# A decoder layer's cross-attention rounds: TensorE's side steps split in halves, norms one round later, router logits from y2's product

### What does this kernel compute?

```python
x = layernorm(x + self_attention(x))            # one head of 128: softmax(q k^T / sqrt(8)) v, then Wo
x = layernorm(x + cross_attention(x, ctx))      # 16 heads of 8, 256 queries x 512 keys
logits = einsum('sbh,eh->sbe', x, router_w)     # 8 experts
e = argmax(logits)                              # one expert for each token
x = layernorm(x + down[e] @ (silu(gate[e] @ x) * (up[e] @ x)))   # inner width 352
```

### Which lines change?

- Six steps of TensorE (k2, qk1, s1, v2, p1T, y1) are split into two halves that stand in two neighbouring chunks; the bank is signalled full after the second. All steps get new chunks, and VectorE a new order.
- nq and nk are made one round later, of squares that the round before left. GpSimd makes the squares of a round only when the shift of s1 is there.
- x2T is gone. The layernorm has no gain or bias, so its logits are rstd (y - mean) W. A positive factor does not change the choice, and y W = aT (Wo Wr) + x1 Wr + bo Wr. So y2's product gets 8 more columns (Wo Wr), a small product of x1T with the router is added into them, and VectorE subtracts mean times the column sums of Wr. Wo Wr, the column sums and bo Wr are made once, at the end of the opening.
- Wo, its transpose and the router's weights come in a transfer of their own.

```diff
-SLOTS = {0: (("q2", "Y"), ("k2", "X")), 1: (("qk1", "Y"), ("T0", "X"), ("T1", "Y")), 2: (("aT", "X"), ("worst", "Y")),
-         3: (("s1", "Y"), ("v2", "X")), 5: (("v1", "Y"), ("p1T", "X")), 7: (("y2", "Y"),), 8: (("y1", "X"),), 10: (("x2T", "X"),),
-         11: (("nq", "Y"),), 12: (("lg", "X"),), 13: (("nk", "Y"),), 14: (("ct", "X"),), 15: (("x1T", "Y"),)}
+HALVES = ("k2", "qk1", "s1", "v2", "p1T", "y1")
+SLOTS = {0: (("k2", "X"), ("q2", "Y")), 1: (("k2", "X"), ("qk1", "Y"), ("T0", "X"), ("T1", "Y")), 2: (("qk1", "Y"), ("aT", "X"), ("worst", "Y")),
+         3: (("nk", "X"),), 4: (("nq", "X"), ("s1", "Y")), 5: (("v2", "X"), ("s1", "Y")), 6: (("v2", "X"),), 7: (("v1", "Y"),), 8: (("p1T", "X"),), 9: (("p1T", "X"),),
+         10: (("y2", "Y"),), 11: (("y1", "X"),), 12: (("y1", "X"),), 14: (("ct", "X"),), 15: (("x1T", "Y"),)}
...
-EXP_BEFORE = {"qk1": 2, "s1": 4}
-DVE_ORDER = ("outputs1", "early", "T0", "T1", "aT", "worst", "q2", "k2", "s1", "v2", "attended", "v1", "p1T", "y2", "y2_statistics", "y1", "x2", "outputs0",
-             "x2T", "y1_statistics", "nq", "lg", "x1", "nk", "ct", "x1T")
+EXP_BEFORE = {"qk1": 3, "s1": 6}
+DVE_ORDER = ("outputs1", "early", "T0", "T1", "aT", "worst", "q2", "k2", "nk", "nq", "s1", "v2", "attended", "v1", "p1T", "outputs0", "y2", "y2_statistics", "lg", "y1",
+             "y1_statistics", "x2", "x1", "x1T", "ct")
...
         sp.wait_ge(xb_ready, 1)
         load_rows(1)
         move_k(-1, 0)
+        sp.dma_start(*w["late_load"]).then_inc(w["late_in"], 16)
...
             elif name == "nk":
-                pe.wait_ge(sk_ready, i + 2)
+                pe.wait_ge(heads_ready, 1)
+                pe.wait_ge(sk_ready, i + 1)
                 last = mm(bank[:], w["heads"][:], sk[:])
             elif name == "y2":
                 pe.wait_ge(aT_ready, i)
                 for n in range(QT):
-                    last = mm(bank[:, n * D:(n + 1) * D], aT[:, n * P:(n + 1) * P], w["wo2"][:])
-            elif name == "x2T":
-                pe.wait_ge(x2_ready, i)
-                for n in range(QT):
-                    last = turn(bank[:, n * P:(n + 1) * P], x2s[:, n, 0:D], w["ident"])
+                    at_ = n * (D + NE)
+                    mm(bank[:, at_:at_ + D + NE], aT[:, n * P:(n + 1) * P], w["wo2_and_router"], True, False)
+                    last = mm(bank[:, at_ + D:at_ + D + NE], x1T_of(i - 1)[:, n * P:(n + 1) * P], w["router"], False, True)
...
-            last.then_inc(filled[bank_of[name, i]], 1)
+            if second:
+                last.then_inc(filled[bank_of[name, i]], 1)
...
         for name, i, _ in OPENING:
             step(name, i, i % 2)
+        pe.wait_ge(bo2_ready, 1)
+        pe.wait_ge(w["late_in"], 16)
+        mm_whole(psO[:, 0, 0:NE], w["wo2T"], w["router"])
+        mm_whole(psO[:, 0, NE:2 * NE], w["route_consts"]["ones"], w["router"])
+        mm_whole(psO[:, 0, 2 * NE:3 * NE], bo2_cols[:], w["router"]).then_inc(router_done, 1)
         pe.wait_ge(vaug_cleared, 2)
         scores(0, 0, 0)
+        pe.wait_ge(router_taken, 1)
...
             elif name == "y2":
-                V.tensor_tensor(t2[:], bank[:, 0:QT * D].rearrange("p (t d) -> p t d", t=QT), x1b_of(i - 1), ALU.add).then_inc(t2_ready, 1)
+                V.tensor_tensor(t2[:], bank[:, :, 0:D], x1b_of(i - 1), ALU.add).then_inc(t2_ready, 1)
+                V.tensor_tensor(raw_logits[:], bank[:, :, D:D + NE], router_sums[:, 1:2].broadcast_to([P, QT, NE]), ALU.add).then_inc(raw_ready, 1)
...
                 if name == "lg":
-                    choose(V, link, r, w["route_consts"], bank[:, 0:NE * QT].rearrange("p (t e) -> p t e", t=QT)).then_inc(chosen_ready, 1)
-                    dve.sem_inc(taken[bank_of[name, i]], 1)
+                    dve.wait_ge(mv2_ready, i)
+                    for n in range(QT):
+                        last = V.scalar_tensor_tensor(logits[:, n], router_sums[:, 0], mv2[:, n, 0:1], raw_logits[:, n], ALU.mult, ALU.add)
+                    link(last)
+                    choose(V, link, r, w["route_consts"], logits[:]).then_inc(chosen_ready, 1)
...
             if "k2" in steps:
+                if "s1" in steps:
+                    pool.wait_ge(shift_ready, i + 3)
                 square_of_q(i)
                 square_of_k(i)
```

More of the change, by code:

```diff
@@ L25 @@
 CH = 16
-END = ("y2", "x2T", "lg", "ct")
-PROJ = ("q2", "k2", "v2", "nq", "nk")
+END = ("y2", "lg", "ct")
+PROJ = ("q2", "k2", "v2")
+NORMS = ("nq", "nk")
 SELF = ("qk1", "v1", "s1", "p1T", "y1", "x1T")
 TURN = ("T0", "T1", "aT")
-SLOTS = {0: (("q2", "Y"), ("k2", "X")), 1: (("qk1", "Y"), ("T0", "X"), ("T1", "Y")), 2: (("aT", "X"), ("worst", "Y")),
-         3: (("s1", "Y"), ("v2", "X")), 5: (("v1", "Y"), ("p1T", "X")), 7: (("y2", "Y"),), 8: (("y1", "X"),), 10: (("x2T", "X"),),
-         11: (("nq", "Y"),), 12: (("lg", "X"),), 13: (("nk", "Y"),), 14: (("ct", "X"),), 15: (("x1T", "Y"),)}
@@ L41 @@
-ORDER = tuple(s for n in range(CH) for s in SLOTS.get(n, ()))
-SLOT = {step: n for n, steps in SLOTS.items() for step, _ in steps}
+HALVES = ("k2", "qk1", "s1", "v2", "p1T", "y1")
+SLOTS = {0: (("k2", "X"), ("q2", "Y")), 1: (("k2", "X"), ("qk1", "Y"), ("T0", "X"), ("T1", "Y")), 2: (("qk1", "Y"), ("aT", "X"), ("worst", "Y")),
+         3: (("nk", "X"),), 4: (("nq", "X"), ("s1", "Y")), 5: (("v2", "X"), ("s1", "Y")), 6: (("v2", "X"),), 7: (("v1", "Y"),), 8: (("p1T", "X"),), 9: (("p1T", "X"),),
+         10: (("y2", "Y"),), 11: (("y1", "X"),), 12: (("y1", "X"),), 14: (("ct", "X"),), 15: (("x1T", "Y"),)}
@@ L44 @@
+ORDER = tuple(dict.fromkeys(s for n in range(CH) for s in SLOTS.get(n, ())))
 OPENING = (("qk1", -2, "Y"), ("k2", -1, "X"), ("s1", -2, "Y"), ("v2", -1, "X"), ("qk1", -1, "Z"), ("p1T", -2, "X"), ("v1", -2, "Y"),
            ("y1", -2, "X"), ("s1", -1, "Y"), ("x1T", -2, "X"), ("q2", -1, "X"), ("p1T", -1, "X"), ("v1", -1, "Y"), ("y1", -1, "X"),
-           ("nk", -1, "Y"), ("nq", -1, "X"), ("x1T", -1, "Y"))
+           ("x1T", -1, "Y"))
 DVE_OPENING = (("k2", -1), ("s1", -2), ("v2", -1), ("p1T", -2), ("v1", -2), ("y1", -2), ("y1_statistics", -2), ("s1", -1), ("x1", -2),
-               ("x1T", -2), ("q2", -1), ("p1T", -1), ("v1", -1), ("y1", -1), ("y1_statistics", -1), ("nk", -1), ("nq", -1), ("x1", -1), ("x1T", -1))
@@ L49 @@
-EXP_BEFORE = {"qk1": 2, "s1": 4}
-DVE_ORDER = ("outputs1", "early", "T0", "T1", "aT", "worst", "q2", "k2", "s1", "v2", "attended", "v1", "p1T", "y2", "y2_statistics", "y1", "x2", "outputs0",
-             "x2T", "y1_statistics", "nq", "lg", "x1", "nk", "ct", "x1T")
+               ("x1T", -2), ("q2", -1), ("p1T", -1), ("v1", -1), ("y1", -1), ("y1_statistics", -1), ("x1", -1), ("x1T", -1))
+EXP_BEFORE = {"qk1": 3, "s1": 6}
+DVE_ORDER = ("outputs1", "early", "T0", "T1", "aT", "worst", "q2", "k2", "nk", "nq", "s1", "v2", "attended", "v1", "p1T", "outputs0", "y2", "y2_statistics", "lg", "y1",
+             "y1_statistics", "x2", "x1", "x1T", "ct")
@@ L54, in parts @@
 def parts(i, B):
-    return ((END if 1 <= i <= B else ()) + (PROJ if 0 <= i + 1 < B else ()) + (SELF if 0 <= i + 2 < B else ())
+    return ((END if 1 <= i <= B else ()) + (PROJ if 0 <= i + 1 < B else ()) + (NORMS if 0 <= i < B else ()) + (SELF if 0 <= i + 2 < B else ())
             + (("early",) if i == B - 1 else ()) + (TURN if i == B else ()) + (("worst",) if i == B else ())
@@ L274, in attention @@
     x2s = sb("x2s", [P, QT, D + 4])
-    x2T = sb("x2T", [P, S])
     half = sb("half", [P, QT])
@@ L278, in attention @@
     NE = w["next_slot"].shape[1]
+    bo2_cols = sb("bo2_cols", [P, P])
+    router_sums = sb("router_sums", [P, 2, NE])
+    raw_logits = sb("raw_logits", [P, QT, NE])
+    logits = sb("logits", [P, QT, NE])
     r = routing_buffers(sb, QT, NE)
@@ L314, in attention @@
     o_out, att_in, aT_ready = sem("outputs_out"), sem("outputs_in"), sem("aT_ready")
+    bo2_ready, router_done, router_taken, raw_ready = sem("bo2_cols_ready"), sem("router_done"), sem("router_taken"), sem("raw_logits_ready")
     bv_ready, wvo_done, wvo_ready = sem("bv_cols_ready"), sem("wvo_done"), sem("wvo_ready")
@@ L440, in turn_columns, with step @@
             return mm_columns(out_, l, ident)
-        def step(name, i, p):
+        def step(name, i, p, half=None):
             beside_scores = 0 <= i < B
+            first, second = half != 1, half != 0
+            halves = range(2)[slice(None) if half is None else slice(half, half + 1)]
             mm = mm_columns if beside_scores else mm_whole
@@ L447, in step @@
             fill = at[name, i]
-            if fill > 1:
+            if first and fill > 1:
                 pe.wait_ge(taken[bank_of[name, i]], fill - 1)
             if name == "qk1":
-                pe.wait_ge(xT_in[i % 2], 16 * ((i + 2) // 2 + 1))
-                mm(bank[:, 0:S], w["wq1"], xTb[:, i % 2])
-                last = mm(bank[:, S:2 * S], w["wk1"], xTb[:, i % 2])
+                if first:
+                    pe.wait_ge(xT_in[i % 2], 16 * ((i + 2) // 2 + 1))
+                for n in halves:
```

(91 more changed lines are left out.)

### What did one profiled run look like?

How to read it: one execution, slowest core, us unless ns; L and a number is a source line. 1 busy time by engine, 2 the same in 40 slices (tenths; PEclk the granted TensorE clock), 3 DMA queues, 4 the chain that set the end, 5 groups by cost and what they waited for, 6 DMA issues and landing times.

```text
span 296.4 us, 10412 instructions
## 1 busy us (share of the span) xinstructions
PE 251.3 (85%) x4102; PEld 165.0 (56%) x4102; DVE 174.4 (59%) x546; ACT 169.8 (57%) x250; POOL 120.6 (41%) x163
## 2 busy tenths in 40 slices
PE   0946599999999999999999998988632999999960
PEld 0635256467667667657657654525221478877850
DVE  0553452457857857857857767655545166777661
ACT  2220257977977967977877868896320245454520
POOL 9423350250264254254254154200212027676674
PEclk9995589999999999999999999999955599999996
DMA  7094419659759649659849649241460123000000
GB/s 222 23 129 92 125 50 134 179 191 149 203 177 164 206 163 188 199 164 163 226 136 188 162 147 165 68 136 31 112 130 23 47 64 95 22 15 25 28 18 6
DMA packets 33988, 35.31 MB, mean 119 GB/s; under 512 B 3969, under 2 KB 29316, under 8 KB 33936
## 3 DMA queue, kind: packets, MB, share of 16 engines
q1 hardware_dynamic: 30696, 30.56, 44.6%
q0 software_dynamic: 1248, 2.14, 2.9%
q10 hardware_dynamic: 1992, 1.90, 2.4%
HBM read 17.13 MB, written 9.52 MB: 90 GB/s over the span
## 4 chain that ended last, share of the span: by engine, by line
PE 57%; issue 13%; POOL 9%; DMA 9%; DVE 6%; ACT 3%; ACTq 1%; POOLq 1%; SPq 1%; DVEq 0%
PE psO L431 17%; PE psS L431 16%; PE psX L431 11%; PE psY L431 9%; POOL out L1424 7%; ACT p L598 2%; DMA slots<-x2s,slot 2%; DMA xTb<-xT 2%; DMA outputs_and_sums<-oS 2%; DMA oT<-outputs_and_sums 2%; PE psG L1316 1%; DMA qst<-q_parts 1%; DVE rden L757 1%; PE psU L1316 1%; DMA q_parts<-qsplit 1%
## 5 line engine op out<-in xcount | busy, mean ns | idle before, releaser
L598 ACT ACTIVATE p<-psS 128x1024 f32<-128x1024 f32 x128 | 127.2, 1024 | 46.9 <-PE psS L431 45.9
L431 PE MATMUL psO<-p,vaug 128*32 128x256 f32 x1024 | 80.3, 383 | 3.0 <-ACT p L598 1.8
L431 PE MATMUL psS<-qst,kst 128*32 128x512 bf16 x1024 | 80.0, 383 | 0.5 <-DMA qst<-q_parts 0.5
L431 PEld LDWEIGHTS psS<-qst,kst 128*32 128x32 bf16 x1024 | 31.4, 97 | 23.2 <-issue 1.3
L431 PEld LDWEIGHTS psO<-p,vaug 128*32 128x32 f32 x1024 | 29.4, 110 | 25.9 <-ACT p L598 13.1
L1424 POOL DMA_INDIRECT out<-y,xs x23 | 23.9, 1039 | 5.4 <-issue 5.4
L882 POOL DMA_INDIRECT slots<-x2s,slot x16 | 16.3, 1018 | 23.6 <-DVE slot L122 20.3
L1286 DVE TENSOR_TENSOR hid<-silu,psU 128x352 f32<-128x352 f32 x23 | 12.0, 521 | 21.2 <-ACT silu L1390 21.2
L1390 ACT ACTIVATE silu<-psG 128x352 f32<-128x352 f32 x23 | 10.7, 464 | 21.0 <-PE psU L1316 21.0
L1420 POOL TENSOR_TENSOR rstd<-ve,half 128x1 f32<-128x1 f32 x23 | 13.0, 567 | 23.5 <-DVE ve L1303 23.1
L1316 PE MATMUL psYs<-down_sb,hidT 128*128 x138 | 19.4, 276 | 1.3 <-ACT hidT L1397 1.3
(11 more groups left out here) (183 smaller groups left out, 425.9 us busy)
## 6 DMA issues: line engine op xcount, KB each, us to landing
kst<-ksplit SPq DMA_DIRECT2D x64, 128.0 KB, 4.4
outputs_and_sums<-oS SPq DMA_DIRECT2D x7, 512.0 KB, 2.8
qst<-q_parts SPq DMA_DIRECT2D x30, 96.0 KB
gu<-gate_up SPq DMA_DIRECT2D x8, 352.0 KB, 5.0
ctxb<-ctxT SPq DMA_DIRECT2D x8, 256.0 KB, 3.6
oT<-outputs_and_sums SPq DMA_DIRECT2D x14, 128.0 KB
q_parts<-qsplit SPq DMA_DIRECT2D x8, 192.0 KB
xs<-slots SPq DMA_DIRECT2D x23, 66.0 KB, 1.8
```

Source lines behind the costliest of these rows:

```text
L431: return nc.tensor.matmul(out_, l, r, start=start, stop=stop, **k)
L598: nc.scalar.activation(p2[:, c % NP2, :], psS[:, c % 2, :], ACT.Exp, scale=SCALE, bias=-CEILING).then_inc(probs_ready, 1)
```

### How fast was the old version?

| what | value |
|---|---|
| median of 3 runs | 297.22 us |
| the profiled execution's own time | 298.23 us |
| its span in the profile | 296.4 us |
| TensorE (PE) busy | 251.3 us, 85% |
| VectorE (DVE) busy | 174.4 us, 59% |
| ScalarE (ACT) busy | 169.8 us, 57% |
| GpSimd (POOL) busy | 120.6 us, 41% |
| share of PE in the chain that ended last | 57% |

### What was predicted before the run?

The prediction took TensorE as the bound, busy 22.26 of 22.30 us in a full round. Its terms, 297.2 - 3 (rounds) - 3.4 (end) + 10.5 (new waits), gave 301 us, range 291 to 307.

### What happened to the run time?

The edit cost 2.2% of the run time.

The changed kernel took 304.51 us (median of 4 executions, 301.92 to 305.16) beside 297.48 us of the kernel before, a ratio of 1.0215 with a 95% interval of 1.0147 to 1.0284: slower. One thing has to be known to read these numbers: executions of both kernels differ in their mean granted TensorE clock, three of the four above are of the lowest, and at like clock the change costs 3.3 us (at most 0.925, medians of five executions each: 304.57 and 301.30) or 3.8 us (0.933 to 0.941, medians of three and ten: 300.88 and 297.07), which is 1.1 to 1.3%.

A forecast was written before the change was run, and what follows sets the result against it.

The forecast's parts named there:

- Slower, by waits of TensorE, about 1.8 us in each of six rounds: In six rounds, new waits of TensorE for other engines were to cost 10 to 11 us in all; slower had chance 0.46.
- x1T after y1: TensorE waits before x1T for y1's layernorm: at least 0.8 us per round, about 1.2 where VectorE reaches y1 late.
- The values of chunk 7: TensorE waits at chunk 7's product with the values, behind the softmax of s1: estimated 0.5 us.
- qk1, whose bank comes free after ct: TensorE waits at qk1 until ct on VectorE frees its bank: estimated 0.5 us.
- Seven rounds give back some 3 us: Dropping the transpose x2T, 0.44 us from its start to the next product, saves TensorE some 3 us over seven rounds.
- TensorE is the bound: In a full round TensorE is busy 22.26 of 22.30 us, ScalarE 17.41; only a removed step takes work off TensorE.
- The end gives 3.4 us: At the end of the last round, t2 to the chosen expert falls from 6.66 to 3.3 us, saving another 3.4 us.
- The other side: Counter-case: waits overlap or fall into ScalarE's slack, some 2 us remain, savings make it 293 us; faster by over 1%: 0.32.

### Why was the prediction right?

**The main cause.** TensorE, busy 22.26 of 22.30 us in a round before the change, waits at three places in a round after it: 0.64 us at k2 (the keys of the next cross-attention) for the bank that ct (the counting) on VectorE gives back late, 0.48 us at the values of chunk 7 for ScalarE, which does the softmax of s1 first, and 0.75 us at x1T (the transpose behind the self-attention) for the layernorm of y1. Rounds 2 to 5 grew from 22.31 to 23.99 us, and the stretch from the first scores to the last x1T by 7.9 us. At the clock of before, round 7 and the end of the attention give 0.9 and 3.0 us back, so that the experts begin 4.3 us later. With three edits that move what is waited for (ct ahead of x1T on VectorE, the softmax behind chunk 7, y2 and y1 a chunk earlier) the rounds are 22.32 us, and the kernel takes 293.41 us beside 297.46.

**Slower, by waits of TensorE, about 1.8 us in each of six rounds: right in kind and nearly in size.** The forecast set 10 to 11 us of waits against 3 us of saved work, a loss of 7.5 us in the rounds; measured were 7.9 us in rounds 0 to 5. That the sums lie so near is partly luck: TensorE's starts lose some 2.4 us in a full round, not 1.8, but round 0 did not grow at all and round 1 by only 1.1 us. The terms differ:
- x1T after y1: forecast 0.8 us at least, about 1.2 where the choice holds VectorE up. Measured 0.75 us.
- The values of chunk 7: forecast 0.5, measured 0.48 us.
- qk1, whose bank comes free after ct: forecast 0.5, measured 0.12 us. The cause named, ct behind x1T on VectorE, was right; the step that suffers is k2, which now comes first and needs ct's own bank: 0.64 us, in no term of the forecast.

**Seven rounds give back some 3 us, because x2T, a transpose, is gone: this step failed.** With the logits part alone, in the old order of the steps, the kernel took 296.09 us beside 298.41, but the round stayed at 22.31 us: TensorE waited 0.44 and 0.33 us for exponentials in the chunks that x2T and lg, the logits' product, had left, and y2 took 0.12 us more. "TensorE is the bound" was read from its busy share, but in the late chunks the exponentials are just behind it: from a chunk's scores to the next values were 0.98 and 0.79 us with x2T and lg between them, 0.87 and 0.76 without. Work taken from TensorE there mostly uncovers the exponentials. How much of the saved work counts in the changed kernel, beside its longer waits, was not separated: its starts lose some 2.4 us and the round grew by 1.7, but some of the difference are small gaps that the kernel before had too. With the three waits edited away the rounds were again no shorter than before.

**The end gives 3.4 us: mis-sized.** From t2, y2's sum on VectorE, to the choice 3.8 us went (6.66 to 2.88 us), more than forecast. But y2, now with 136 columns and two router products, took 1.97 us to t2 in place of 0.75, which the forecast left out. The stage to the experts was 2.3 us shorter at a granted clock of 0.60; in an execution that had 0.64 there, as the kernel before had, it was 3.0 us shorter.

**The total: 301 forecast, 304.5 measured.** At equal clock the sum was nearly met. A second profiled execution of the changed kernel, of 300.88 us, had the granted clock of the kernel before in the stages up to the experts (within 0.01 ahead of 60 us, 1.00 in the rounds, 0.64 behind them), and its experts begin 4.3 us later than before the change (232.14 for 227.84 us); the forecast's terms make 4.1. Of the missing 3.5 us, 1.8 go with a lower clock: the execution of 304.51 us agrees with the other within 0.2 us up to the scores of round 7, and then is 1.1 us longer in that round, at 0.92 for 1.00, and 0.7 us before the experts, at 0.60 for 0.64. No term of the forecast stood for that. Another 1.0 us is the base: the profiled execution of the kernel before took 298.23 us, not 297.2. The two executions also differ by 2.0 us in the experts (0.90 and 0.93), but the kernel before ran these in 68.6 us at 0.90 as well.

**The other side.** It was said that the time would be 293 us if the waits fell into slack. They did not. That the kernel took 293.4 us with three waits edited away does not bear the argument out: its rounds were 22.32 us, so the saving of 3 us in the rounds, which that sum needs, was not there either.

**How the page misleads here.** Between 60 and 178 us of the changed kernel TensorE is busy 111.45 of 118.00 us, 94%, and the listed waits come to 5.9 us. Its starts show more: some 2.4 of 24.0 us in a full round. The Trainium skill, "Perfetto Trace Analysis", section Identifying the Most-Contended Engine, says that a matmul's busy share is not a good measure of how close a kernel is to roofline, because pipelined instructions look smaller in the trace. The trace agrees that the share misleads, but here by the opposite: a product's row is 0.61 to 0.64 us long and the next starts 0.43 us after it, so up to 0.2 us of a late start are hidden.

### What carries over to other kernels?

When an engine that sets the pace works in a fixed order beside three others, a step's place has two ends: it must come late enough for its input and early enough for the one who waits for its output. Add up the chain behind each moved step (here y1, statistics, root, layernorm: 3.3 us from the start of y1's sum on VectorE to x1T's start) and count the work that stands between on the pacing engine. Also ask whose turn comes when its work shrinks: here ScalarE stood so close behind that a round lost two steps, whose places had been 0.44 and 0.36 us, for 0.12 us more in y2, and stayed 22.3 us long.

### What was not expected of the hardware?

The same instructions, after nearly the same wait, ran at different clocks. At the start of round 7 TensorE stands still in both profiled executions of the changed kernel; the view names nothing that it waited for, and that it was q's last transfer, issued 195.29 us after the start, is likely but not shown. First the execution of 304.51 us, then that of 300.88 us:

```profile
198.84 1.04 PE L437 MATMUL psS<-qst,kst 128*32 128x512 bf16 x8 [1.79 <-issue]
199.64 1.09 PE L437 MATMUL psO<-p,vaug 128*32 128x256 f32 x8
200.50 1.09 PE L437 MATMUL psS<-qst,kst 128*32 128x512 bf16 x8
201.35 1.07 PE L437 MATMUL psO<-p,vaug 128*32 128x256 f32 x8
```

```profile
199.02 0.62 PE L437 MATMUL psS<-qst,kst 128*32 128x512 bf16 x8 [1.96 <-issue]
199.45 0.62 PE L437 MATMUL psO<-p,vaug 128*32 128x256 f32 x8
199.88 0.62 PE L437 MATMUL psS<-qst,kst 128*32 128x512 bf16 x8
```

In the first a product takes 0.80 to 0.86 us from start to start, and the mean granted clock from 198.84 to 202.50 us is 0.53, mostly the lower level of 1.2 GHz. In the second it takes 0.43 us at 1.00, the level of 2.4 GHz, though its wait was the longer one. Ahead of both waits the clock was 1.00. What decides between the two was not tried.
